# Full attention on one core: value steps of 256 queries, each between two score products, in place of 512

## The diff under test

Each value step of a block is cut in four quarters of 256 queries. They stand after the pieces 2, 4, 5 and 7 of the next block, each right behind the first-stage products of that piece, in place of two halves after the pieces 3 and 7. The start flag is set on the first quarter of each bank. The signals `o_half` and `prob_free` are given by the quarters 1 and 3.

```diff
-        def values(pe, u, r, part):
-            ...
-            for c0, t0, n in (runs[:1], runs[1:])[part]:
-                for j in range(G):
-                    last = pe.matmul(o[32 * j:32 * j + HD + 1, t0:t0 + n], v9[:, u // UPB, u % UPB, r, j, :],
-                                     prob[r % 2][:, j, c0:c0 + n], start=r == 0, stop=r == NT - 1,
-                                     skip_group_check=True)
-            if part == (1 if len(runs) > 1 else 0):
+        QUARTER = T // 4
+        VALUE_STEPS = {2: 0, 4: 1, 5: 2, 7: 3}
+
+        def values(pe, u, r, q):
+
+            c = slice(q * QUARTER, (q + 1) * QUARTER)
+            for j in range(G):
+                last = pe.matmul(o[32 * j:32 * j + HD + 1, c], v9[:, u // UPB, u % UPB, r, j, :], prob[r % 2][:, j, c],
+                                 start=r == 0 and q % 2 == 0, stop=r == NT - 1, skip_group_check=True)
+            if q == 3:
                 last.then_inc(prob_free, 1)
-            elif r == NT - 1:
+            elif q == 1 and r == NT - 1:
                 last.then_inc(o_half, 1)
...
                     elif n_piece == 0:
                         issue(min(2 * due, limit))
+                    if 2 * j + n_piece in VALUE_STEPS and (r or m):
+                        q = VALUE_STEPS[2 * j + n_piece]
+                        if q == 0:
+                            pe.wait_ge(prob_ready, STEPS * u + G * sum(wide[:r]) + 2)
+                            if r == 1:
+                                pe.wait_ge(o_kept, 2 * u + 2)
+                        values(pe, *((u, r - 1) if r else (u - 1, NT - 1)), q)
...
-                if j % 2 == 1 and r == 0 and m:
-                    if j == 1:
-                        pe.wait_ge(prob_ready, STEPS * u + 2)
-                    values(pe, u - 1, NT - 1, j // 2)
-                if j % 2 == 1 and r >= 1:
-                    if r == 1 and j == 1:
-                        pe.wait_ge(o_kept, 2 * u + 2)
-                    if j == 1:
-                        pe.wait_ge(prob_ready, STEPS * u + G * sum(wide[:r]) + 2)
-                    values(pe, u, r - 1, j // 2)
...
-            for part in range(2):
-                values(pe, NU - 1, NT - 1, part)
+            for q in range(4):
+                values(pe, NU - 1, NT - 1, q)
```

## The program it belongs to

```python
q = (h @ wq).reshape(B, S, N_HEADS, D_HEAD)
k = (h @ wk).reshape(B, S, N_HEADS, D_HEAD)
v = (h @ wv).reshape(B, S, N_HEADS, D_HEAD)
scores = jnp.einsum('bshd,bthd->bhst', q, k) * scale
attn = jax.nn.softmax(scores, axis=-1)
ctx = jnp.einsum('bhst,bthd->bshd', attn, v).reshape(B, S, d)
X = X + ctx @ wo
```

## Where the time went without the edit

| what | value |
|---|---|
| time, median of 3 runs | 2143.78 us |
| profiled execution: its time, its span | 2141.64 us, 2139.8 us |
| TensorE, VectorE, ScalarE busy in 400 us of full attention (1200 to 1600 us) | 388.81, 325.21, 296.56 us |
| granted TensorE clock there | 1.00 (2.4 GHz) |
| mean of one value matmul record (L538), 2048 records | 595 ns |
| mean of one maximum (L678), one exponential (L633) | 1219 ns, 596 ns |

### Profiler output for the unedited kernel

One profiled execution on the slowest core, in us unless ns is written; L12 is line 12 of the kernel. 1 busy time (PEld: TensorE's weight loads), 2 busy tenths in 40 slices (PEclk: granted clock), 3 DMA queues, 4 the chain that ended last, 5 costly groups with the idle time before them and its releaser, 6 DMA issues. The chain is left out here.

```text
span 2139.8 us, 33085 instructions
## 1 busy us (share of the span) xinstructions
PE 1734.7 (81%) x10776; PEld 790.3 (37%) x10776; DVE 1395.9 (65%) x3135; ACT 1124.9 (53%) x1998; POOL 608.3 (28%) x695
## 2 busy tenths in 40 slices
PE   6799999995639973438899999999999996669990
PEld 4233333323629972223222222222222221646880
DVE  4888888852353325879887888888888860454554
ACT  4266666662425545113477777777777775332334
POOL 5034443343564542333000000000000001272662
PEclk8699999997659996757799999999999998769995
DMA  4444445513112221006011111211111100211224
GB/s 129 117 96 109 104 105 111 108 37 89 37 50 65 73 84 46 0 0 178 8 24 27 30 27 30 40 34 27 27 27 27 30 4 7 84 50 38 85 78 125
DMA packets 135327, 126.58 MB, mean 59 GB/s; under 512 B 28192, under 2 KB 117840, under 8 KB 130576
## 3 DMA queue, kind: packets, MB, share of 16 engines
q1 hardware_dynamic: 126096, 106.02, 20.9%
q0 software_dynamic: 9088, 18.70, 2.6%
HBM read 71.71 MB, written 50.84 MB: 57 GB/s over the span
## 5 line engine op out<-in xcount | busy, mean ns | idle before, releaser
L678 DVE TENSOR_REDUCE att_negmax<-att_one 128x1 f32<-128x1024 f32 x512 | 602.8, 1219 | 124.7 <-PE att_one L505 124.6
L505 PE MATMUL att_st<-in_q,in_k 96*128 96x512 bf16 x1024 | 391.6, 385 | 13.2 <-ACT att_prob L633 4.9
L505 PE MATMUL att_one<-in_k,in_q 96*128 96x512 bf16 x1024 | 360.1, 397 | 22.9 <-DVE att_negmax L678 14.3
L633 ACT ACTIVATE HT<-att_st 128x512 f32<-128x512 f32 x512 | 279.5, 596 | 150.9 <-PE att_st L505 150.7
L633 ACT ACTIVATE att_prob<-att_st 128x512 f32<-128x512 f32 x512 | 277.6, 596 | 92.2 <-PE att_st L505 92.1
L721 POOL TENSOR_TENSOR OT<-OT,att_recip 128x1024 f32 x16 | 37.7, 2355 | 788.2 <-DMA att_recip<-rsum 788.2
L505 PEld LDWEIGHTS att_st<-in_q,in_k 96*128 96x128 bf16 x1024 | 97.4, 96 | 428.4 <-ACT att_prob L633 190.5
L1024 DVE CUSTOM_DVE_ANT_0 att_junk<-att_one,band 128x387 bf16<-128x387 f32 (+1 forms) x448 | 226.7, 539 | 35.5 <-PE att_one L841 33.2
L977 ACT ACTIVATE att_prob<-att_st 128x774 f32<-128x774 f32 (+1 forms) x224 | 175.1, 787 | 118.9 <-PE att_st L866 117.7
L1664 POOL DMA_INDIRECT sent<-moe_ys,dis_target x156 | 156.7, 1005 | 156.9 <-ACT moe_ys L1784 129.0
L841 PE MATMUL att_one<-in_k,in_q 96*128 96x387 bf16 (+1 forms) x448 | 152.3, 341 | 20.8 <-DVE att_tops L1024 18.1
(11 more groups left out here) (312 smaller groups left out, 2271.7 us busy)
## 6 DMA issues: line engine op xcount, KB each, us to landing
slots<-blank SPq DMA_DIRECT2D x64, 258.0 KB, 5.0
moe_xs<-slots SPq DMA_DIRECT2D x78, 129.0 KB, 2.2
in_q<-parts SPq DMA_DIRECT2D x48, 193.5 KB
in_k<-parts SPq DMA_DIRECT2D x48, 193.5 KB
in_q<-parts SPq DMA_DIRECT2D x48, 192.0 KB
in_k<-parts SPq DMA_DIRECT2D x48, 192.0 KB
OT<-sent SPq DMA_DIRECT2D x16, 512.0 KB, 7.3
parts<-OT SPq DMA_DIRECT2D x24, 258.0 KB, 6.4
```

Source lines behind the costliest of these rows:

```text
L505: last = pe.matmul(dst[:, c:c + n], left[:, j, r * P:(r + 1) * P], right[:, j, t0:t0 + n], start=True, stop=not masks, skip_group_check=True)
L633: act.activation(prob[r % 2][:, j, c0:c0 + n], st[:, step % 2, 0:n], ACT.Exp, scale=SCALE).then_inc(prob_ready, 1)
L678: dve.tensor_reduce(negmax[buf][:, k:k + 1], one[k % 2][:, 0:width(r)], AX.X, ALU.max, negate=True).then_inc(one_free, 1)
```

## Measured

The edit cost 1.6% of the run time.

The kernel with the quarters takes 2179.8 us, the median of 4 runs (2178.44 to 2183.29), against 2144.61 us before in the same comparison: ratio 1.0162, 95% interval 1.0139 to 1.0185. It is slower by 35 us. The forecast was 2168 us, with 2120 to 2196 as the range.

What follows compares the result with a forecast made beforehand. The prediction took TensorE to bound steady key blocks and ScalarE's starvation the last unit: 2143.8 + 31 (15 steady units) − 7 (last unit) = 2168 us, range 2120 to 2196.

Steps and rivals of the forecast that it cites:

- A value step costs about 0.20 us for entering and leaving.: Second layer's full attention: each value step pays about 0.20 us on TensorE beyond streaming; the change doubles entries and exits.
- A key block needs 6.0 us of TensorE against 5.74 us.: Steady key block, second layer's full attention: TensorE time rises from 5.74 to 6.0 us, about 0.15 us of waiting hidden before.
- 15 units as steady and alike: Second layer's full attention: 15 units of 8 key blocks each take the longer block time, +31 us.
- ScalarE starves behind one long step; shorter steps lift the last unit by 7 us.: Last unit, without first-stage products: starvation is the bound; shorter steps cut a block from 5.7 to perhaps 4.8 us, about −7 us.
- The strongest way to the other side: passages cost 0.10 us, the rest being a wait for ScalarE.: Full attention: entry and exit cost 0.10 us, blocks 5.6 us, time about 2117 us; faster by over 0.5% got 0.27.

## Looking back

### Why the prediction was right, and where its terms were off

The forecast was "slower, by 24 us" (2168 us, 2120 to 2196); measured were 35 us more, 2179.8 us.

**The main cause.** TensorE is the bound of a steady key block, and each passage from the score products into a value step and back costs it 0.22 us beyond the streaming, and 0.01 us more before the second product behind it. The change has four such passages in a block in place of two: 2 × 0.23 = 0.46 us more, of which 0.11 us come back, as a small wait for ScalarE ahead of each of the two old steps is gone. That is the 0.345 us by which the block grew, 5.732 to 6.077 us; 14 units of 8 blocks make nearly 40 us, and the last unit gives 3.6 us back. Extra value steps of zero weights put into the kernel before, with nothing to wait for, cost those 0.22 us each beyond their streaming; quarters kept in pairs at the old places, so that the passages stay two, gave back the old time (2153.1 against 2150.1 us).

**"A value step costs about 0.20 us for entering and leaving."** Right, 0.22 us. It was read from the starts of the rows: product, value step, product. The forecast did not say what the cost is. The runs do: one fp32 step of the same streaming on the full array cost 0.01 us of it, four bf16 matmuls in groups of 32 partitions 0.20 us. It belongs to the change between the full array and its split into column groups, and not to the change of type; the width of the weights, 128 columns against 9, was not varied by itself. On it the Trainium skill says, in TensorEngine Tiling (Array Packing), section Key Properties: "Changing tiling mode (not just tile) drains the TensorE". The traces agree, with 0.09 us ahead of the first record of the groups and about 0.1 us behind the streaming.

**"A key block needs 6.0 us of TensorE against 5.74 us."** The mechanism was right and the size small. With the measured distances the work is 16 × 0.216 + 4 × 0.646 = 6.04 us, and the second product behind each step, 0.01 us late, makes it 6.08 us with no wait left. Before it was 5.60 us, 0.02 us for such second products and 0.11 us of waiting (the forecast had about 0.15 us). The rounding of 0.646 to 0.64, of 0.216 to 0.215, and the late second products were 0.08 us in a block, which is 9 us in 14 units. The forecast counted 15 units as steady and alike: that term was +31 us and came out as nearly +40 us, all of it in 14 units; the fifteenth grew by 0.1 us alone, because its first-stage products end before it does.

**"ScalarE starves behind one long step; shorter steps lift the last unit by 7 us."** Half right: the direction holds, the size was twice too large. The last unit's blocks fell from 5.79 to 5.06 us, not to 4.8 us; six of them gave 4.4 us, the end of the unit took 0.8 us back, and the unit fell by 3.6 us. TensorE's work there is 8 × 0.216 + 4 × 0.646 = 4.31 us and ScalarE's 8 × 0.54 = 4.3 us, so neither alone fills the 5.06 us. TensorE waits about 0.7 us for ScalarE in each block, at the two products between the block's last value step and the next block's first, where three products stand in a row; ScalarE idles 0.27 us twice elsewhere. Whether another place of the quarters would close this was not tried.

**"The strongest way to the other side: passages cost 0.10 us, the rest being a wait for ScalarE."** Excluded by the extra value steps of zero weights, which wait for nothing and cost 0.22 us beyond their streaming. A wait for ScalarE that the split removes was there, but it was 0.11 us in a whole block, beside that cost and not part of it.

**What the forecast did not see.** It treated the places of the steps as free. They were free for the quarters in a steady block, where no wait is left, but not in general: halves behind the third and the sixth piece, with TensorE's work unchanged, took 2240.9 us, as ScalarE then idled 1.13 and 0.92 us at the steps in place of 0.70 us twice. And steps made fewer instead of more, one of 1024 queries in a block, took 2235.6 us: one passage saved, and ScalarE idle for 1.3 to 2.1 us at a time. Of the five arrangements that were timed, the old one was the fastest, with the quarters in pairs at the old places level with it, between the cost of passages on one side and ScalarE's starvation on the other.

### What to carry to other kernels

Before a long step on TensorE is cut to feed another engine, read from the trace what one passage costs: distance from the product before plus distance to the product after, less the streaming of both. If TensorE fills the period, each further cut costs that much, and the starved engine's gaps only became more numerous; the cut paid where TensorE had room, in the last unit. An extra step with zero weights at a free place measures the passage by itself, and changing its type or its split one at a time tells what the cost belongs to.

### What the runs showed of the hardware

- Going from full-array matmuls to matmuls in four groups of 32 output partitions and back cost 0.20 to 0.22 us at the clock of 1.00, in fp32 and bf16 alike, and 0.01 us more before the second product behind. Between bf16 and fp32 on the full array nothing of the kind was seen (0.01 us).
- Weight loads ran ahead under the matmul before (0.21 us ahead, even an fp32 load of 128 columns of 0.19 us), but not across a change of split, where they started with their matmul.
- Four fp32 matmuls in four groups streamed together: a step of 512 columns took 0.426 us more than one of 256 (0.979 against 0.553 us), and two steps of 256 back to back had no further gap between them (0.984 us against 0.979 us for 512 columns at once).
